# A transformer layer on eight cores: the feed-forward product taken one half of the tokens at a time

**Trace summary.** The page is one execution under the profiler, slowest core; times in us unless marked ns, Lnnn a source line. Parts: engine busy times, 40 slices in busy tenths (PEclk is TensorE's granted clock), DMA queues, the critical chain, the costliest instruction groups (busy, mean ns, idle before and its releaser), DMA issues.

```text
span 2356.7 us, 22905 instructions; the slowest of 8 cores (2324.7 to 2356.7 us)
## 1 busy us (share of the span) xinstructions
PE 1400.3 (59%) x8242; PEld 799.0 (34%) x8242; DVE 680.4 (29%) x1316; ACT 467.2 (20%) x870; POOL 188.1 (8%) x208
## 2 busy tenths in 40 slices
PE   3985969988605666555530566655556971359810
PEld 2543855557502233322210222322222431224310
DVE  1000220001224444444432444444442015430033
ACT  0110001110252211122245222112221113211222
POOL 2121011210120000000012000000000110001000
PEclk9876889998855555555555555555556985579955
DMA  6999579997400000000000000000004772427533
GB/s 85 87 97 126 74 106 95 118 123 86 63 0 1 9 10 10 9 10 10 9 9 0 1 10 9 9 10 9 10 1 54 72 90 109 146 21 68 54 138 125
DMA packets 279807, 122.22 MB, mean 52 GB/s; under 512 B 236946, under 2 KB 273938, under 8 KB 275602
## 3 DMA queue, kind: packets, MB, share of 16 engines
q0 software_dynamic: 237168, 74.49, 30.8%
q1 hardware_dynamic: 42530, 46.27, 6.1%
HBM read 174.26 MB, written 20.97 MB: 83 GB/s over the span
## 4 chain that ended last, share of the span: by engine, by line
PE 50%; DVE 16%; DMA 14%; ACT 11%; issue 8%; DVEq 1%; ACTq 0%; SPq 0%; POOL 0%; POOLq 0%
PE psS L447 8%; PE psO L648 8%; PE psPT L625 7%; PE psO L509 6%; DVE abf L632 5%; ACT abf L600 5%; PE psS L478 5%; PE psO L987 4%; PE psS L580 3%; PE psO L762 3%; DVE psS L592 3%; DMA abf<-wv 3%; PE psS L584 3%; DMA abf<-wo 2%; DMA af<-x 2%
## 5 line engine op out<-in xcount | busy, mean ns | idle before, releaser
L600 ACT ACTIVATE abf<-psS 128x640 bf16<-128x640 f32 x256 | 180.2, 704 | 760.9 <-DVE psS L592 402.8
L580 PE MATMUL psS<-abf 64*128 64x512 bf16 x256 | 140.8, 587 | 293.3 <-POOL af L377 165.7
L648 PE MATMUL psO<-abf 128*64 128x128 bf16 x1280 | 181.8, 307 | 191.1 <-DVE abf L632 191.1
L592 DVE SCALAR_TENSOR_TENSOR psS<-psS,af 128x640 f32<-128x640 f32 x256 | 206.5, 830 | 151.3 <-PE psS L588 151.3
L625 PE MATMUL psPT<-abf 128*128 128x128 bf16 x1280 | 182.0, 308 | 103.9 <-DVE abf L619 103.9
L632 DVE COPY abf<-psPT 128x640 bf16<-128x640 bf16 x256 | 125.8, 491 | 325.6 <-PE psPT L625 325.6
L648 PEld LDWEIGHTS psO<-abf 128*64 128x64 bf16 x1280 | 127.7, 160 | 251.8 <-issue 251.8
L509 PE MATMUL psO<-abf 128*128 128x256 bf16 x1536 | 180.4, 283 | 29.2 <-DMA abf<-wv 29.2
L447 PE MATMUL psS<-abf 128*128 128x256 bf16 (+1 forms) x1024 | 187.6, 352 | 6.7 <-DMA abf<-wk 6.7
L517 DVE CAST abf<-psO 128x256 bf16<-128x256 f32 x96 | 40.7, 424 | 515.5 <-PE psO L509 515.5
L509 PEld LDWEIGHTS psO<-abf 128*128 128x128 bf16 x1536 | 155.4, 102 | 54.2 <-issue 31.0
(11 more groups left out here) (115 smaller groups left out, 1039.6 us busy)
## 6 DMA issues: line engine op xcount, KB each, us to landing
abf<-wk POOLq DMA_DIRECT2D x32, 512.0 KB, 6.8
abf<-wq POOLq DMA_DIRECT2D x32, 512.0 KB, 8.2
abf<-wv POOLq DMA_DIRECT2D x16, 1024.0 KB, 10.8
abf<-qscr SPq DMA_DIRECT2D x16, 512.0 KB, 4.1
af<-x SPq DMA_DIRECT2D x8, 1024.0 KB, 6.7
abf<-wo POOLq DMA_DIRECT2D x16, 512.0 KB, 6.8
y1scr<-af SPq DMA_DIRECT2D x8, 1024.0 KB, 4.7
af<-y1scr SPq DMA_DIRECT2D x8, 1024.0 KB, 6.7
```

The lines of the kernel that those rows point to most:

```text
L580: t.matmul(psap(psS[sb], 0, [[1, 512]]), lhs, kT[kch][krs:krs + 64, w0:w0 + 512], start=True, stop=(n == 1), tile_position=tp)
L592: tok_t = OP("V", lambda v, sb=sb, hh=hh: v.scalar_tensor_tensor(out=psap(psS[sb], 0, [[1, 640]]), in0=psap(psS[sb], 0, [[1, 640]]), scala ...
L600: tok_e = OP("S", lambda s, sb=sb, h=h, k=k: s.activation(pbuf[k][:, :], psap(psS[sb], 0, [[1, 640]]), ACT.Exp, scale=-1.0, accum_out=dsum ...
L648: ins = t.matmul(psap(psO[ob], slot * 128, [[1, 128]], row0=orow, nrows=64), vT[vch][:, h2 * 64:(h2 + 1) * 64], ptsb[ptb][:, i5 * 128:(i5 ...
```

**Starting point.**

- time, median of 2 runs: 2343.68 us (2342.84 to 2344.52)
- profiled execution: its own time, span of its slowest core: 2358.28 us, 2356.7 us
- PE busy / share of span: 1400.3 us / 59%
- DVE busy / share of span: 680.4 us / 29%
- ACT busy / share of span: 467.2 us / 20%
- base product `psO` L987, PE busy: 117.2 us, 512 matmuls
- DMA packets of the software queue: 237168, 74.49 MB

**Reference program.**

```python
# layer 0 (seq_postln), x is 1 x 8192 x 2048
x = _layernorm(x + _L0_attn_ref(x, Wq, Wk, Wv, Wo, dog_params, sinks))
x = _layernorm(x + _L0_ffn_ref(x, weight, lora_A, lora_B, router_w))

def _L0_ffn_ref(x, weight, lora_A, lora_B, router_w):     # 8 experts, rank 16, top 2
    base = jnp.einsum('btd,od->bto', x, weight)            # weight 2048 x 2048
    logits = jnp.einsum('btd,ed->bte', x, router_w)
    probs = jax.nn.softmax(logits, axis=-1)
    topk_vals, topk_idx = jax.lax.top_k(probs, TOP_K)
    topk_vals = topk_vals / topk_vals.sum(axis=-1, keepdims=True)
    w_dense = jnp.zeros((N, NUM_EXPERTS)).at[...].set(topk_vals)
    Ax = jnp.einsum('nd,erd->ner', x_flat, lora_A)
    expert_out = jnp.einsum('ner,ne,eor->no', Ax, w_dense, lora_B) * SCALING
    return base + expert_out
```

**Change tried.** The loop over output tiles moves inside the loop over halves: half 0 is routed and goes through all 16 output tiles, then half 1 does. Each weight tile is therefore loaded once for each half, 32 loads in all. The two weight buffers move to another place (`wtb`, over the attention output `afm`, which is read for the last time in the output projection), and their first loads wait for the output projection's last matmuls instead of LN1's end. The matmuls of half `n` wait for the `yfm` blocks of that half alone. The PSUM bank of a group is `o % 2` instead of `n`.

```diff
+    wtb = [bv(REG + 10496 + b * 2048, 2048, f"wtb{b}") for b in range(2)]
...
+    yfm_done_n = [[], []]
...
+                    yfm_done_n[n].append(tok_ev)
...
         for n in range(2):
...
-                    deps=[tok_rw, psO_free[0]] + yfm_done, tick=(i == NCH - 1))
+                    deps=[tok_rw, psO_free[0]] + yfm_done_n[n], tick=(i == NCH - 1))
...
-                    deps=[tok_at, psO_free[1]] + yfm_done, tick=(i == NCH - 1))
+                    deps=[tok_at, psO_free[1]] + yfm_done_n[n], tick=(i == NCH - 1))
...
-        for o in range(NCH):
-            b = o % 2
-            tok_w = OP("G", lambda g, o=o, b=b: g.dma_start(
-                out=bap(REG + 6400 + b * 2048, [[128, 16], [1, 128]]),
-                in_=bass.AP(wt_in, o * 128, [[DM, 128], [DM * 128, 16], [1, 128]])),
-                deps=[wsb_free[b]] + (list(fWO["y1"]) + [yfm_done[-1], fWO["sq"]]
-                                      if o < 2 else []),
-                dma="dG")
-            last = None
-            for n in range(2):
-                pb = (o * 2 + n) % 2
+            for o in range(NCH):
+                b = o % 2
+                tok_w = OP("G", lambda g, o=o, b=b, n=n: g.dma_start(
+                    out=bap(REG + 10496 + b * 2048, [[128, 16], [1, 128]]),
+                    in_=bass.AP(wt_in, o * 128, [[DM, 128], [DM * 128, 16], [1, 128]])),
+                    deps=[wt_free[b]] + (list(fWO["wsb"])
+                                         if (n, o) in ((0, 0), (0, 1)) else []),
+                    dma="dG")
+                pb = o % 2
                 for i in range(NCH):
                     OP("T", lambda t, i=i, n=n, b=b, pb=pb: t.matmul(
                         psap(psO[pb], 0, [[1, 512]]),
-                        wsb2[b][:, i * 128:(i + 1) * 128],
+                        wtb[b][:, i * 128:(i + 1) * 128],
                         yfm[i][:, n * 512:n * 512 + 512],
                         start=(i == 0), stop=False),
-                        deps=[tok_w, psO_free2[pb]] + yfm_done, tick=False)
+                        deps=[tok_w, psO_free2[pb]] + yfm_done_n[n], tick=False)
                 last = OP("T", lambda t, o=o, n=n, pb=pb: t.matmul(
...
+                wt_free[b] = last
...
-            wsb_free[b] = last
```

More of the change, by code:

```diff
@@ L883, in ffn @@
         scax_tok = [fWO["r1"], fWO["r1"]]
+        wt_free = [None, None]
+        psO_free2 = [None, None]
+        ffm_ev = {}
         for n in range(2):
@@ L970, in ffn @@
             scax_tok[n] = tok_sc
-        wsb_free = list(fWO["wsb"])
-        psO_free2 = [psO_free[0], psO_free[1]]
-        ffm_ev = {}
-        for o in range(NCH):
-            b = o % 2
-            tok_w = OP("G", lambda g, o=o, b=b: g.dma_start(
-                out=bap(REG + 6400 + b * 2048, [[128, 16], [1, 128]]),
-                in_=bass.AP(wt_in, o * 128, [[DM, 128], [DM * 128, 16], [1, 128]])),
-                deps=[wsb_free[b]] + (list(fWO["y1"]) + [yfm_done[-1], fWO["sq"]]
-                                      if o < 2 else []),
-                dma="dG")
-            last = None
-            for n in range(2):
-                pb = (o * 2 + n) % 2
+            if n == 0:
+                psO_free2[0] = psO_free[0]
+                psO_free2[1] = tok_sc
+            for o in range(NCH):
[7 more added lines that the diff above has]
+                pb = o % 2
                 for i in range(NCH):
@@ L1003, in ffn @@
                 ffm_ev[(o, n)] = tok_ev
-            wsb_free[b] = last
+            psO_free[0] = psO_free2[0]
+            psO_free[1] = psO_free2[1]
         yb_free = list(fWO["xb"])
```

**Forecast.** Bound: each buffer's round of issue, landing, wake-up and group. Each half: 5.1, 7 rounds of 12.2 and 3.8, 94 us; twice that 188 against 122.0 us adds 66 us, giving 2408 us, range 2390 to 2436.

**After the run.** New time over old: 1.0358, so slower.

| | before | after |
|---|---|---|
| time, median of all runs | 2344.38 us (10 runs, from 2339.98) | 2433.4 us (11 runs, from 2422.24) |
| ratio, 95% interval | | 1.0358 (1.0333 to 1.0382), that is about 84 us |
| PE busy in the whole span | 1400.3 us | 1441.8 us |
| wait of the product's matmuls for a weight tile | 1.0 us | 64.7 us |

The change made the kernel 3.6% slower. The ratio leaves out slow executions, in which the cores of one die run at a lower mean clock, while the medians above include them; the profiled one of the changed kernel was slow on cores 4 to 7. The last two rows are the pages' own, from core 5 before and core 4 after.

What follows compares the result with a forecast made beforehand.

Steps and rivals of the forecast that it cites:

- The direction and the cause: Feed-forward base product: each weight tile fetched twice through two buffers, 32 loads for 16, adding 66 us; slower 0.89.
- The transfer rate itself isn't the limit: Weight loads: 12 loads of this size were issued in 59 us, 4.9 us each, at a full DMA share.
- Nothing returns on the other side: Routing and layer norms: narrower waits on yfm free nothing, and the earlier first load was hidden before; no gain.
- the overlap that would have held the time at 2344 us: Half 0's product beside half 1's first norm would hide about 66 us; strongest way to no change, within 2% 0.09.
- The group behind the wait: Product matmuls after a weight load: a group of 3.6 + 0.2 us within a round taken as 12.2 us.
- this slower group: Product group at a lowered clock as PE idles over a third: round up to 14 us or so, setting upper bound.
- the 20 to 25 us that the clock alone would have been worth: Clock theory of the filler run: all groups take 3.6 us, saving about 20 to 25 us against the changed kernel.

**Why the prediction was right.**

- **The direction and the cause were right.** The prediction had every weight tile loaded a second time through the same two buffers, so that a buffer's load is no longer hidden. That is the main cause of the 84 us lost: a load lands in about 7 us, and while it does there is only one other group of matmuls, 3.8 us, to hide behind, so TensorE waits in every round (a round is one buffer's way through issue, landing, wake-up and group). It is shown from both sides. With each tile loaded once and kept on the chip, in the new loop order, the kernel took 0.9957 of the time before (0.9931 to 0.9983). With the old order and each tile loaded twice it took 1.0355 (1.0318 to 1.0391); the changed kernel took 1.0358 (1.0333 to 1.0382). The loop order, the PSUM bank by tile and the moved buffers together cost nothing that shows.

- **"The transfer rate itself isn't the limit" was right, though the number behind it showed less than it was taken for.** With four buffers and the same 32 loads the kernel took only 1.0036 of the time before (1.0013 to 1.0059). What counts is the way round of one buffer. In the kernel before, two groups used a tile, so a buffer's load had 7.3 us of matmuls to hide behind, just about what it needed. The prediction took a DMA share of 1.02 in the stage of keys and queries, with a load every 4.9 us, as full. It was not: with four buffers the share reached 1.38, at 122 GB/s against 97. And each of those 12 loads had itself waited for a matmul, up to 7.49 us, so TensorE set their spacing too.

- **"Nothing returns on the other side" was right but for 3 to 5 us.** The prediction had the narrower waits on `yfm` free nothing. On core 1 they freed a wait of 0.94 us for the last copy into `yfm`, since half 0 doesn't need it. The first router matmuls took 4.05 us where they had taken 6.21, the second ones 3.55 against 5.28; in all, the two routings became 4.0 us shorter there and 1.9 to 2.7 us on cores 0, 2 and 3. The router matmuls of half 1 now stand right behind a product and take 3.55 us on each of cores 0 to 3. The layer norms overlap nothing: LN2's first transpose still starts when the last product matmul ends, at 2294.56 us. So the overlap that would have held the time at 2344 us did not come.

- **The group behind the wait was mis-sized, and this is the term that missed.** The forecast added 66 us: 14 rounds of 12.2 us (0.7 for the issue, a landing of about 7.5 between the 6.6 and 8.2 us seen before, 0.2 to wake TensorE, 3.8 for the group) and the groups at both ends of each half, 188 us for the product in place of 122. Measured on core 1 were 212.5 us, +90.5, less 4 of the point above; on cores 0 to 3 the stretch of routing and product grew by 83.6 us. That is the 84 us of the kernel, inside the forecast's 46 to 92 but near its upper end. Of the 24 us between 188 and 212.5, the landings made 1: the 14 on the chain of core 1 average 7.6 us, 8.1 in half 0 and 7.1 in half 1. The groups made 22: the 18 on the chain took 89.4 us, where the forecast had 67.8 (5.1 for each half's first, 3.6 for the others). Behind a landing they averaged 5.1 us. So the rounds were 12.6 to 15.5 us, 13.6 on average. The granted clock was 0.81 in half 1 against 1.00 before: between its two levels, 1.2 and 2.4 GHz, it was down for part of each round, after a wait of about 4 us. The prediction named this slower group, with a round of 14 us, but only as what bounds the range above; in half 1 it was the normal case. The Trainium skill, page "TensorE: Matmul & The Clock Gate", section "HAM oscillation — how this bites in real kernels", describes a kernel in which each burst of matmuls behind a DMA wait starts at the slow clock; there the burst is shorter than the wait. The trace agrees in half 1 in that each burst starts slow, with 5.30 us or more for its first group and 3.62 us for the second, but here the two groups together, 9 to 10 us, are longer than the wait of 4 us.

- **The clock and the landing aren't independent terms.** With filler matmuls in the wait the slow group was back at 3.61 us in most rounds, but the landings went from a median of 6.9 us to 8.0, and the stretch of routing and product gave back 8 us, not the 20 to 25 us that the clock alone would have been worth. Longer landings took about a third of what the groups gave on core 1, 5 of 16 us. Why the landing grows isn't settled: the loads come more often (12.6 us a round in place of 13.7), and whether they crowd each other on one core or across the eight wasn't tried.

- **The landing time has to be read, not calculated.** By the fit in the Trainium skill, page "DMA: Bandwidth & Descriptors", section "Anatomy of one DMA — SWDGE (gpsimd) path", a load of 1 MB would take about 4.4 us, an estimate (2.0 us and 2.4 us for the bytes); the traces show 6.6 us before and 6.9 after, so the measurement decides. With 4.4 us a round would have been 9.1 us, and the loss about 23 us (half of it, 5.1 + 7 x 9.1 + 3.8, is 72.6 us, against 61).

**What to carry to other kernels.**

Before a loop is turned so that a loaded tile serves fewer matmuls, set the way round of one buffer (issue, landing, wake-up, use) against the matmuls that all the buffers hold; here 11.4 us and more stood against two groups of 3.8 us. If it doesn't fit, add buffers before anything else: two more took nine tenths of the loss away (84 us to 9), though each landing took 11.2 us then in place of 6.9. And where TensorE is made to wait about 4 us in each round, price the group behind the wait at its slow time, 5.3 us or more here and not 3.6.

**What the runs showed of the hardware.**

- Loads in parallel raise the rate but not each one's speed: with two buffers a median of 6.9 us to landing, at 74 to 76 GB/s and a DMA share of 0.76 to 0.79 in half 1; with four buffers 11.2 us, at 122 GB/s and a share of 1.38. Even with two buffers it is no constant: where their loads moved 88 GB/s, in half 0, two landings on the chain took 7.93 and 8.17 us.
- A group behind a wait of about 4 us in half 1 took 5.30 to 6.01 us, at a granted clock of 0.81 over the stretch; the next, with no wait, 3.62 us. The length of the last wait doesn't settle it: behind waits of 1.45 and 2.82 us a group took 3.61 us, behind 1.97 and 3.22 us 5.30 us, and on core 0 one behind 3.92 us took 3.61 us.
- Holding the clock up with useless matmuls did what it was meant to do, 3.61 us for most groups and a granted clock of 1.00, but it was worth 8 us in the trace and nothing measurable in the time; the landings took longer, 8.0 us against 6.9.
